# First layer of a recurrent transformer: value matmuls, down projection, a tangent and the high parts moved to other steps

**Trace summary.** How to read it: one execution, slowest core, us unless ns; L and a number is a source line. 1 busy time by engine, 2 the same in 40 slices (tenths; PEclk the granted TensorE clock), 3 DMA queues, 4 the chain that set the end, 5 groups by cost and what they waited for, 6 DMA issues and landing times. The chain is left out here.

```text
span 1390.1 us, 35676 instructions
## 1 busy us (share of the span) xinstructions
PE 1136.6 (82%) x14369; PEld 686.3 (49%) x14369; DVE 860.2 (62%) x2181; ACT 804.7 (58%) x1337; POOL 224.4 (16%) x238
## 2 busy tenths in 40 slices
PE   6539979377788979889786489999999999999976
PEld 5325767122233333333334246666666666666665
DVE  6771131324577868677667526777777777777785
ACT  1203334077777777777771126666666666666674
POOL 3006200102111120111101001212121212121221
PEclk9999999688999999999995599999999999999998
DMA  9301301000000000000000023232323232222220
GB/s 271 85 0 40 82 20 36 13 1 13 3 15 8 7 14 0 14 8 7 15 1 15 0 57 84 66 71 64 70 64 71 64 70 64 68 67 69 65 52 8
DMA packets 179553, 60.46 MB, mean 43 GB/s; under 512 B 145256, under 2 KB 176338, under 8 KB 179408
## 3 DMA queue, kind: packets, MB, share of 16 engines
q1 hardware_dynamic: 177360, 54.71, 15.9%
q0 software_dynamic: 2048, 3.71, 1.0%
HBM read 33.30 MB, written 25.56 MB: 42 GB/s over the span
## 5 line engine op out<-in xcount | busy, mean ns | idle before, releaser
L966 ACT ACTIVATE probs<-ps 128x1024 f32<-128x1024 f32 x256 | 252.7, 1030 | 21.5 <-PE ps L806 20.9
L820 PE MATMUL ps<-probs,v_aug 128*32 128x512 f32 x1024 | 145.8, 643 | 1.3 <-ACT probs L966 0.8
L1553 POOL TENSOR_TENSOR att<-att,att_mem 128x512 f32<-128x512 f32 x56 | 71.5, 1276 | 390.0 <-DVE att_mem L1617 390.0
L806 PE MATMUL ps<-qk_t 32*128 32x512 f16 x512 | 97.3, 401 | 44.3 <-ACT probs L966 41.5
L806 PEld LDWEIGHTS ps<-qk_t 32*128 32x128 f16 x512 | 23.3, 91 | 181.5 <-ACT probs L966 109.0
L500 ACT ACTIVATE x<-ps,b_t 128x512 f32<-128x512 f32 (+2 forms) x88 | 50.3, 585 | 100.4 <-PE ps L446 99.2
L1500 ACT ACTIVATE att_t<-ps 64x256 f32<-64x256 f32 x256 | 95.9, 375 | 12.2 <-PE ps L1424 7.5
L1505 ACT ACTIVATE prob<-prob 128x512 f32<-128x512 f32 x64 | 40.4, 631 | 80.2 <-DVE prob L1589 80.2
L1517 ACT ACTIVATE sk<-ps 128x512 f32<-128x512 f32 x64 | 38.2, 597 | 72.7 <-PE ps L1353 72.1
L1334 PE MATMUL ps<-xn_t_all,wq_t 128*64 128x256 f32 x512 | 70.6, 397 | 8.7 <-ACT att_t L1500 3.6
L1585 DVE TENSOR_REDUCE smax<-ps 128x8 f32<-128x512 f32 x64 | 44.2, 690 | 49.9 <-PE ps L1347 49.9
(11 more groups left out here) (272 smaller groups left out, 2406.5 us busy)
## 6 DMA issues: line engine op xcount, KB each, us to landing
vd<-v_stage SPq DMA_DIRECT2D x256, 64.0 KB, 2.0
v_rows<-vd SPq DMA_DIRECT2D x256, 64.0 KB, 2.5
xs<-zeros SPq DMA_DIRECT2D x1, 2240.0 KB, 10.5
rows<-xs SPq DMA_DIRECT2D x7, 320.0 KB, 5.0
ys<-rows SPq DMA_DIRECT2D x7, 320.0 KB, 2.5
x<-in_L_attn_x SPq DMA_DIRECT2D x8, 256.0 KB, 4.6
x_b<-in_L_attn_x SPq DMA_DIRECT2D x8, 256.0 KB, 2.9
out<-x_all SPq DMA_DIRECT2D x32, 64.0 KB, 2.1
```

What stands on the lines that cost most here:

```text
L806: mm = pe.matmul(bank[2 * (m % 2) + k], qk_t[rows_j, g, 1, kb * P:(kb + 1) * P], qk_t[rows_j, g, 0, :], start=True, stop=True)
L820: mm = pe.matmul(bank[4][32 * j:32 * j + 32, :], v_aug[:, kb, g * HG + j, :], probs0[:, (m - 1 + j // 2) % 4, j % 2 * TOK:(j % 2 + 1) * TO ...
L966: act.activation(probs0[:, m % 4, :], ps[:, 2 * (m % 2):2 * (m % 2) + 2, :].rearrange("p a n -> p (a n)"), ACT.Exp, scale=SCALE0).then_inc ...
L1553: g.tensor_tensor(att[:, m % 2], att[:, m % 2], att_mem[:], ALU.add).then_inc(a.att_done, 1)
```

**Old kernel.**

| What | Value |
|---|---|
| time, median of 3 runs | 1392.96 us (1390.5 to 1395.71) |
| the profiled execution | 1391.78 us, its span 1390.1 us |
| granted TensorE clock, mean of the span | 0.942 |
| one full stage, 503 to 561 us (58 us) | PE busy 49.04, ACT 43.84, DVE 44.28, POOL 9.42 us |
| probabilities (L966) | 256 of 1030 ns |
| value matmuls (L820) | 1024, 145.8 us |
| o_sb copies (L970), 237 to 826 us | 24, idle before them 46.3 us, waiting for PE |
| high parts (L998), 237 to 826 us | 16 of 1064 ns, idle before them 11.4 us, waiting for POOL, longest 7.0 us |

**Task.**

```python
# layer 0: attention with 16 heads of 8, q and k normalised per head
q = q / norm(q); k = k / norm(k)
attn = softmax(einsum('bhqd,bhkd->bhqk', q, k) * sqrt(8))
s = xn + einsum('bhqk,bhkd->bhqd', attn, v) @ out_w.T + out_b
x = x + s * silu(moe(xn))              # moe: routed experts, made before this part
# layer 1's ffn, on xn = layernorm(x); fp4 rounds blocks of 16 to an fp4 grid
h = silu(fp4(xn) @ fp4(w_gate).T) * (fp4(xn) @ fp4(w_up).T)   # 352 wide
g = silu(fp4(h) @ fp4(w_down).T)
```

**Modification.** Four things are put elsewhere in the same stages. The value matmuls of steps 15 and 23 are issued right behind the scores of their step, ahead of the projection (step 15) and the down projection (step 23). The down projection of 24 matmul instructions is issued in two halves, at steps 23 and 24, and its tangent is taken at step 26. The tangent of the third gate is taken at step 7 and no longer at 8, where it stood behind the o_sb copy. The two high parts go from steps 25 and 26 to 27 and 29, the transposes of xn1 from 25 to 27 and their copy from 27 to 28. No arithmetic changes.

```diff
--- before.py
+++ after.py
@@ -747,6 +747,8 @@
         HQ_AT = (17, 20, 21)
         HQ_BANK = (7, 6, 7)
         GATE_UP_AT = (2, 4, 6, 8)
+        GATE_TANH_AT = (4, 6, 7, 10)
+        VALUES_FIRST = (15, 23)
         SQUARES_AT = 21
 
         def part_views(a):
@@ -868,6 +870,8 @@
                     for m in range(STEPS):
                         if attn and m + 2 < STEPS:
                             scores(pe, m + 2)
+                        if attn and m in VALUES_FIRST:
+                            values(pe, m)
                         if m == 0 and prev is not None:
                             turn_o(pe, GROUPS0 - 1)
                         if m == 12 and prev is not None:
@@ -909,7 +913,7 @@
                             turn_o(pe, g)
                         if m in GATE_UP_AT and prev2 is not None:
                             gate_up(pe, GATE_UP_AT.index(m))
-                        if m == 25 and prev is not None:
+                        if m == 27 and prev is not None:
                             pe.wait_ge(s.s0_done, 1)
                             if prev2 is not None:
                                 pe.wait_ge(s.hq_t_done, 3)
@@ -931,9 +935,9 @@
                                     mm = pe.transpose(bank[HQ_BANK[k]][0:w, i * P:(i + 1) * P],
                                                       ffn_h[:, i * INTER + i0:i * INTER + i0 + w], ident[:])
                                 mm.then_inc(s.hq_turned, 1)
-                        if m == 23 and prev2 is not None:
+                        if m in (23, 24) and prev2 is not None:
                             pe.wait_ge(s.hq_t_done, 3)
-                            for i in range(TT):
+                            for i in range(2 * (m - 23), 2 * (m - 23) + 2):
                                 for k, (i0, w) in enumerate(IB):
                                     mm = pe.matmul(bank[6][:, i * P:(i + 1) * P], hq_t[0:w, k, i * P:(i + 1) * P], wd_t[0:w, k, :],
                                                    start=(k == 0), stop=(k == 2))
@@ -947,7 +951,7 @@
                             for i in range(TT):
                                 mm = pe.transpose(bank[6][:, i * P:(i + 1) * P], xq[:, i * P:(i + 1) * P], ident[:])
                             mm.then_inc(s.xq_turned, 1)
-                        if attn and m % 2 == 1:
+                        if attn and m % 2 == 1 and m not in VALUES_FIRST:
                             values(pe, m)
 
                 @block.scalar
@@ -977,20 +981,20 @@
                         if m == 10 and prev is not None:
                             act.wait_ge(s.gathered, 16 * TT)
                             act.activation(tanh0[:], moe[:], ACT.Tanh, scale=0.5).then_inc(s.tanh_done, 1)
-                        if m - 2 in GATE_UP_AT and prev2 is not None:
-                            i = GATE_UP_AT.index(m - 2)
+                        if m in GATE_TANH_AT and prev2 is not None:
+                            i = GATE_TANH_AT.index(m)
                             act.wait_ge(s.gu_done, i + 1)
                             act.activation(ffn_t[:, i * INTER:(i + 1) * INTER], bank[6][:, 0:INTER], ACT.Tanh,
                                            scale=0.5).then_inc(s.gtanh_done, 1)
                         if m == SQUARES_AT and nxt is not None:
                             act.wait_ge(s.qkv_kept, 2 * TT)
                             act.activation(flat_n, flat_qk, ACT.Square).then_inc(s.squared, 1)
-                        if m == 27 and prev is not None:
+                        if m == 28 and prev is not None:
                             act.wait_ge(s.xn1_turned, 1)
                             act.activation(xn1_t_all[:, bass.ds(prev * TOK, TOK)], bank[7], ACT.Copy).then_inc(s.xn1_t_done, 1)
-                        if 25 <= m < 27 and nxt is not None:
-
-                            a = m - 25
+                        if m in (27, 29) and nxt is not None:
+
+                            a = (m - 27) // 2
                             act.wait_ge(s.scaled, 1)
                             if attn and a == 0:
                                 act.wait_ge(s.qk_turned, GROUPS0)
@@ -1000,8 +1004,8 @@
                             if m - 2 == HQ_AT[k] and prev2 is not None:
                                 act.wait_ge(s.hq_turned, k + 1)
                                 act.activation(hq_t[0:w, k, :], bank[HQ_BANK[k]][0:w, :], ACT.Copy).then_inc(s.hq_t_done, 1)
-                        if m == 24 and prev2 is not None:
-                            act.wait_ge(s.down_done, 1)
+                        if m == 26 and prev2 is not None:
+                            act.wait_ge(s.down_done, 2)
                             act.activation(ffn[:], bank[6], ACT.Tanh, scale=0.5).then_inc(s.dtanh_done, 1)
                     if prev is not None:
                         act.wait_ge(s.xq_turned, 1)
```

**After the run.** New time over old: 0.9954, so close to no change.

| | before | changed |
|---|---|---|
| median | 1393.54 us (1390.5 to 1399.12, 11 runs) | 1386.74 us (1381.33 to 1391.81, 11 runs) |
| ratio | | 0.9954, 95% interval 0.9938 to 0.997 |
| the profiled execution | 1391.78 us, span 1390.1 us | 1383.28 us, span 1381.5 us |
| granted clock, mean of the span | 0.942 | 0.935 |

The kernel is faster by 0.46% by the ratio (interval 0.30 to 0.62%), and by 6.8 us between the medians, where 16 us were forecast. A profile is of one execution, and that of the change is one of its faster ones, 3.5 us under its median.

A forecast was written before the change was run, and what follows sets the result against it. Bound by the order in which TensorE and ScalarE hand over banks, and one nearly unbroken VectorE run. Five full stages 13.5 us, plus 3 and 2, give 18.5; less 2.5, 1377 us is forecast, range 1369 to 1386.

The forecast's parts named there:

- five inner parts: First gate product to end of the xq rounding in each full stage: 1.8 us less each, 9.0 us in all.
- five legs: End of the xq rounding to the next stage's first gate product: 0.9 us less each, 4.5 us in all.
- stage without new projections: The stage after the full ones: same savings at the third gate and at step 23, about 3 us.
- up to the first full stage: The first two attention stages: they lose part of their waits for GpSimd, about 2 us together.
- waits not seen; all that follows: Whole kernel: 2.5 us taken off the summed gain for waits the prediction had not seen.
- The tangent at step 7 starts VectorE's chain 1.8 us earlier: Third gate: tangent runs at 516.5, ahead of the o_sb copy, so VectorE's chain behind it starts about 1.8 us earlier.
- The output copies of steps 16 and 24 wait less: Value matmuls go ahead of projections: the 1.93 us wait shrinks by about 0.9, the 3.15 us wait loses its 2.94 us blocker.
- The tail is set by the xq rounding: Stage end: rounding ends at about 553.8 instead of 555.5, last copy near 556.3 instead of 558.97.
- 2.7 us per full stage: Each of five full stages: the last copy ends 2.7 us earlier, 13.5 us in all.
- The first two attention stages gain about 2 us together: Start of the attention stages: part of their waits for GpSimd goes, about 2 us for both.
- 2.5 us off for waits not seen: Deduction of 2.5 us from the summed gain of 18.5 us, for unseen waits.
- The way to not faster: Stage tail: later high parts delay the xq rounding 1.9 us, tangent's wait eats the rest, 1397 us; chance within 0.5% 0.06.

**Why the prediction was wrong in size.**

The direction was right, the size was not: 1377 us with a range of 1369 to 1386 was forecast, and the median was 1386.74 us, a gain of 6.8 us in place of 16. A gain of 0.46% is also under the 0.5% that had been given a chance of 0.92 to be passed.

**The main cause: TensorE's clock took back most of what the order gained.** A full stage can be cut in two at events of VectorE: the inner part runs from its first gate product (the first step of layer 1's ffn on VectorE) to the end of the xq rounding (the last), and the leg from there over the barrier to the next stage's first gate product. The forecast has no term for the clock, and so priced the legs at the full clock that they had before. With the waits gone, TensorE is done early and sits idle for 1.97 us for VectorE's rounding at the end of a stage, then for some 2.1 us at the barrier. Behind that the granted clock was 0.5 of 2.4 GHz, that is 1.2 GHz, for 3 to 10 us at a time: in one such leg the last value matmuls took 1.94 us for 1.07 and the transposes behind the barrier 1.89 for 1.07. The five legs across the barriers took 71.01 us, where they had been 66.90. With small matmuls that compute nothing put into TensorE's idle time ahead of the xq transposes, behind the last values and behind the first transposes, the clock stayed at 1.00 in all five legs, they took 62.12 us, and the kernel took 1377.03 us. So 8.9 us (71.01 less 62.12) had gone in these five legs alone. The profiled spans of the two kernels are 6.4 us apart (1381.5 and 1375.1): with the fillers 4.3 us more are won ahead of the first full stage, but slow stretches lie elsewhere, and one inner part took 45.00 us for 43.41 and the stage without new projections 48.05 us for 43.29. In all profiles together, a leg is 12.3 to 12.5 us at a granted clock of 1.00, 13.0 to 13.4 at 0.87, 13.8 to 14.0 at 0.75 or 0.76, and 14.7 to 14.8 at 0.65, if the tail has the new order; one leg at 0.68 took 15.87, as its slow stretch lay over a gate's matmuls as well (2.71 us for 1.45).

The Trainium skill, on the page "TensorE: Matmul & The Clock Gate", Part 1, says that "the default state is throttled, and activity releases the throttle". The fillers here agree: activity without any use kept the full clock. Of a kernel's start the same part says that the number of slow matmuls differs between runs of one kernel. The runs here show such a spread for the whole span: over eleven runs of the changed kernel the mean granted clock went from 0.937 to 0.926, and the time, roughly in step, from 1381.33 to 1391.55 us.

**The terms laid beside the two profiled executions** (spans of 1390.1 and 1381.5 us):

| gain, us | forecast | profiles |
|---|---|---|
| five inner parts | 9.0 (5 x 1.8) | 6.5 |
| five legs | 4.5 (5 x 0.9) | -4.1 |
| stage without new projections | 3 | 6.0 |
| up to the first full stage | 2 | -0.7 |
| waits not seen; all that follows | -2.5 | 0.9 |
| sum | 16 | 8.6 |

The legs are 8.6 us short of the forecast, more than the whole shortfall of 7.4 us; the other rows together come out 1.2 us above it. The median gain is 1.8 us under that of the profiles, and where the other runs lost it was not measured.

**Step by step.**

- *The tangent at step 7 starts VectorE's chain 1.8 us earlier.* Right in mechanism, too large. VectorE had waited only 1.12 us for that tangent; before that it was dividing the first half of the gated product, as its timeline before shows:

```profile
516.88 0.89 DVE L145 TENSOR_TENSOR ffn_h<-ffn_h,qrecip 128x704 f32<-128x704 f32 x1
518.89 0.52 DVE L1058 SCALAR_TENSOR_TENSOR ffn_t<-ffn_t,ps 128x352 f32<-128x352 f32 x1 [1.12 <-ACT ffn_t L983]
```

From first to fourth gate product the stage took 11.62 us for 12.83, so 1.2 us. The idle time of TensorE (1.86 us) was taken for the gain, where the waiting time of the engine that carries the chain was the bound. 0.6 us over five stages is 3 us of the error.
- *The output copies of steps 16 and 24 wait less, as their value matmuls are issued ahead of the projections, but VectorE still sets the time of the next projection.* Right: the waits fell from 1.93 to 1.09 us and from 3.15 us to none, and the next projection then waited 0.72 us for VectorE.
- *The tail is set by the xq rounding, and the last copy comes 0.9 us earlier beyond VectorE's gain.* This is the step that failed: it took the clock across the barrier as given. In the changed kernel the five legs together grew by 4.1 us, where 4.5 us less was forecast; only one was shorter than before (12.98 us), and three were 1.3 to 1.5 us longer. At the full clock the step would have been right: there a leg took 12.33 to 12.46 us in the kernel with all fillers, for 13.26 to 13.43 before, about 1.0 us less.
- *2.7 us per full stage.* At the full clock it is 43.4 and 12.4 us, 55.8 for 58.1, so 2.3 us. The profile of the change shows 57.62, so 0.5 us. That the kernel with all fillers came to 1377.03 us, the very forecast, is luck: its five full stages gained 9.7 us in the profile, where 13.5 were forecast, and it does more work.
- *The stage without new projections gains 3 us.* Too little: its inner part went from 38.77 to 35.88 us and what follows from 10.56 to 7.41 us, where the clock went from 0.84 to 1.00. That is 6.0 of the 8.6 us between the two profiled spans. Here the clock gave part of it, in the same program in which it took elsewhere: with the tangent's move alone, and the clock at 1.00 too, the second of the two stretches took 8.97 us, so some 1.6 of its 3.15 us are the clock's and 1.6 us the order's.
- *The first two attention stages gain about 2 us together.* The last copy of the first came 3.2 us earlier (333.15 to 329.93 us) and that of the second at the same time as before (384.28 and 384.14 us): the second, in which the clock stood at 0.5 for its first matmuls, gave nearly all of it back, and the first gate product of the first full stage came 0.7 us later than before.
- *2.5 us off for waits not seen.* The allowance was for waits, and little over a quarter of the 8.9 us that the clock took in the legs.
- *The way to not faster: the later high parts hold back the xq rounding.* It did not come: from the fourth gate product to the end of the rounding the stage took 31.79 us for 31.88.

**No part can be priced by itself.** With the tangent's move alone the kernel took 1393.95 us, no gain in the median (ratio 0.997 to 1.0019); with all the other moves and not the tangent's it took 1402.74 us, 0.68% slower than before; together they gave 0.46% less. Summing parts would have given a slower kernel. In the profile of the first case most of the 1.2 us won inside each stage went into legs of 14.3 to 14.4 us for 13.4, at a clock of 0.88 to 0.94, with the tail's order untouched; in the second nothing was won inside and the legs had a clock of 0.65 to 0.87. These two profiles took 8.3 and 6.9 us less than the medians of their kernels, so they do not show all that the parts cost.

**What stays open.** The runs show that filling idle time on both sides of the barrier kept the clock in the legs, and what a slow leg costs. That the idle time of 1.97 us made the clock fall is not shown by itself, as with the tangent's move alone the clock fell in the legs without it. They do not show why the clock falls in one leg and not in the next with the same order: with matmuls only ahead of the xq transposes, one leg of five kept it. The kernel before had as much idle time at its barriers, and a wait of 1.80 us of TensorE for ScalarE late in the stage, at step 25, and in its five full stages the clock fell behind that wait and never at the barrier. Of the 1.6 us that layer 1 was shorter in the profiled execution of the change (584.2 us for 582.6, from its first projections to the end), no part was looked into, as no code of it changed.

**What to carry to other kernels.**

When reordering removes waits from TensorE, look at where the idle time gathers next, and at the granted clock of those stretches, before the gain is counted: here 1.97 us ahead of a barrier and 2.1 us at it went with a lower clock across it (0.65 to 0.87 in the legs), where before 1.86 and 1.80 us inside the stage, with the same 2.1 us at the barrier, had left the legs at 1.00. Where a tail must wait, useful late work or a few cheap matmuls into a free bank are worth a trial, and whole kernels have to be timed, since the parts don't add. The gain of an earlier producer is near the time its consumer waited for it (1.12 us waited, 1.2 us gained), and not what a third engine waited behind both (1.86 us).

**What the runs showed of the hardware that was not expected.**

The changed kernel with 11 useless matmuls in each full stage took 1377.03 us, 9.7 us (0.7%) less than without them. What a stretch at the low clock costs hangs on what it falls on. Late in the inner part, in the order of before with the tangent moved alone, its cost is put at 0.1 us, an estimate (43.50 us at a granted clock of 0.96, and 43.41 in the changed kernel, whose order differs, at 1.00); in the middle of the inner part, with the new order and fillers, it cost 1.6 us (45.00 and 45.06 us, also at 0.96), and in the new order without the tangent's move 0.7 to 0.8 us (45.35 and 45.46 us for 44.65); across a barrier 0.6 to 2.4 us, and 3.5 us in the leg of 15.87 us. And with one tangent of 0.46 us moved, some 40 us ahead of a barrier, and nothing else, the clock of the five legs was 0.88 to 0.94 where it had been 1.00.
